# Score matmuls in pairs of heads over three PSUM banks, shared side banks, and both normalisations on GpSimd

### What is the reference?

```python
def attn(q, k, v, v_mask, Wq, Wk, Wv):
    wq, wk, wv = (heads(a @ W) for a, W in ((q, Wq), (k, Wk), (v, Wv)))   # (b, 16, s, 16)
    scores = einsum('bhqd,bhkd->bhqk', wq, wk) / sqrt(16)
    scores = scores - (1 - v_mask) * 1e9 - causal * 1e9
    return einsum('bhqk,bhkd->bhqd', softmax(scores), wv)

def ffn(x, Wg, W1, W2, W3):
    w = top2_softmax(x @ Wg)                                  # (b, s, 8)
    return sum(w[..., e:e+1] * ((silu(x @ W1[e]) * (x @ W2[e])) @ W3[e]) for e in range(8))

x = x + tanh(g_xattn) * attn(layernorm(x), ctx, ctx, mask, Wq, Wk, Wv)
x = x + tanh(g_ffn) * ffn(layernorm(x), Wg, W1, W2, W3)
```

### What does the change do?

The scores of two heads are computed at every even step. Their four matmuls alternate between partitions 0 to 63 and 64 to 127, and three banks take turns to hold the scores, so bank 5 goes from the queries to the scores. The side work shares two banks: context, keys, values and output rows in bank 6; input columns, queries, normalised columns and logits in bank 7. The output rows of a batch are therefore transposed and gated in two halves, at two steps each. Both normalisations move from VectorE to GpSimd, right behind its reciprocal square roots. The second normalisation's columns are transposed one step later.

```diff
-        ps_S = bank[0:2]
+        ps_S = (bank[0], bank[1], bank[5])
         ps_T = bank[2:4]
         ps_O = bank[4]
-        ps_XQ = bank[5]
-        ps_CK = bank[6]
-        ps_VL = bank[7]
-        ps_A = (ps_CK, ps_VL)
+        ps_CKAV = bank[6]
+        ps_XQNL = bank[7]
+
+        def score_bank(par, n):
+
+            return ps_S[(HEADS * par + n) % 3]
+
+        def ps_A(q_last, t):
+
+            return ps_XQNL if q_last and t == QT - 1 else ps_CKAV
...
-        VALUES_COPY = 11
-        RESIDUAL = 2
+        VALUES_COPY, NORMS2_COPY = 11, 13
+        ROWS_2 = 8
+        GATES, STATISTICS2 = (5, 7), 9
         OUTPUTS_PREV = {1: 2, 4: 3}
-        ROWS, NORMS2, LOGITS = 6, 12, 15
+        ROWS, NORMS2, LOGITS = 6, 13, 15
         OUTPUTS_NOW = {9: 0, 13: 1}
...
+            def normalise(q, src, mv, rs, dst, s_rstd, s_out):
+                pool.wait_ge(s_rstd, q + 1)
+                pool.sem_inc(passed_pool, 1)
+                for t in range(QT):
+                    pool.tensor_scalar(dst[:, t, :], src[:, t, :], mv[:, t, 0:1], rs[:, t:t + 1],
+                                       ALU.subtract, ALU.mult).then_inc(s_out, 1)
+
...
                     pool.tensor_tensor(ln_rs[:, :], ln_ve[:, :], neg_half[:, :], ALU.pow).then_inc(rstd1, 1)
+                    normalise(q, x_in, ln_mv, ln_rs, xn_b, rstd1, xn_made)
...
                     pool.tensor_tensor(ln2_rs[:, :], ln2_ve[:, :], neg_half[:, :], ALU.pow).then_inc(rstd2, 1)
+                    normalise(b - 1, x_res[1 - par], ln2_mv, ln2_rs, xn2_b, rstd2, xn2_made)
...
                             upper_queries(b + 1)
                         if n == VALUES_COPY:
                             copy_values(b + 1, 1 - par)
-                    if n == NORMS2 and prev:
...
-            def normalise(q, src, mv, rs, dst, s_rstd, s_out):
...
-                        out=probs[:, n % NSM, t, :], in0=ps_S[n % 2][:, t * S:(t + 1) * S], in1=penalty[b_par][:, t, :],
...
-            def gate_outputs(q):
-
-                dve.wait_ge(a_full, q + 1)
-                for t in range(QT):
-                    dve.reciprocal(recip[:, t, :], padded_heads(ps_A[t])[:, :, DEPTH]).then_inc(recip_made, 1)
-                dve.wait_ge(recip_made, QT * (q + 1))
-                for t in range(QT):
-                    dve.scalar_tensor_tensor(
-                        out=attn[:, t, :].rearrange("p (h d) -> p h d", d=DEPTH),
-                        in0=padded_heads(ps_A[t])[:, :, 0:DEPTH], scalar=gate_x[:, 0:1],
-                        in1=recip[:, t, :].unsqueeze(2).to_broadcast([P, HEADS, DEPTH]),
-                        op0=ALU.mult, op1=ALU.mult).then_inc(a_out, 1)
+            def gate_outputs(q, t, last=False):
+                rows_out = padded_heads(ps_A(last, t))
+                dve.wait_ge(a_full, QT * q + t + 1)
+                dve.reciprocal(recip[:, t, :], rows_out[:, :, DEPTH]).then_inc(recip_made, 1)
+                dve.wait_ge(recip_made, QT * q + t + 1)
+                dve.scalar_tensor_tensor(
+                    out=attn[:, t, :].rearrange("p (h d) -> p h d", d=DEPTH),
+                    in0=rows_out[:, :, 0:DEPTH], scalar=gate_x[:, 0:1],
+                    in1=recip[:, t, :].unsqueeze(2).to_broadcast([P, HEADS, DEPTH]),
+                    op0=ALU.mult, op1=ALU.mult).then_inc(a_out, 1)
 
             def copy_logits(q):
                 dve.wait_ge(l_full, q + 1)
                 dve.sem_inc(passed_dve, 1)
                 dve.tensor_copy(logits[:, bass.ds(QT * q, QT), :],
-                                ps_VL[:, 0:QT * E].rearrange("p (t e) -> p t e", e=E)).then_inc(l_out, 1)
+                                ps_XQNL[:, 0:QT * E].rearrange("p (t e) -> p t e", e=E)).then_inc(l_out, 1)
...
-                            normalise(b + 1, x_in, ln_mv, ln_rs, xn_b, rstd1, xn_made)
...
-                        if n == ROWS:
-                            gate_outputs(b - 1)
-                        if n == ROWS + RESIDUAL and not now:
+                        if n in GATES:
+                            gate_outputs(b - 1, GATES.index(n), last=not (now or nxt))
+                        if n == STATISTICS2 and not now:
 
                             dve.wait_ge(x_copied, b)
                             dve.wait_ge(a_out, FREE_A + QT * b)
                             dve.tensor_tensor(x_res[1 - par][:, :, :], x_res[1 - par][:, :, :], attn[:, :, :], ALU.add).then_inc(x2_made, 1)
-                        if n == ROWS + RESIDUAL:
+                        if n == STATISTICS2:
                             dve.wait_ge(x2_made, b)
                             dve.sem_inc(passed_dve, 1)
                             statistics(b - 1, x_res[1 - par], ln2_st, stats2)
-                        if n == ROWS + RESIDUAL + 1:
+                        if n == STATISTICS2 + 1:
                             variances(b - 1, ln2_st, ln2_mv, ln2_ve, stats2, aggr2, ve2)
-                        if n == ROWS + RESIDUAL + 2:
-                            normalise(b - 1, x_res[1 - par], ln2_mv, ln2_rs, xn2_b, rstd2, xn2_made)
                         if n == LOGITS:
                             copy_logits(b - 1)
...
-                    pe.matmul(ps_S[1][:, 0:S], ident[:, :], causal[:, 0, :], start=True, stop=True)
+                    pe.matmul(ps_S[2][:, 0:S], ident[:, :], causal[:, 0, :], start=True, stop=True)
...
-            def context_in(q, prev):
-                if prev:
-                    pe.wait_ge(a_out, QT * (q - 1))
+            def context_in(q, now):
+                if now:
+                    pe.wait_ge(v_out, q)
                 pe.wait_ge(loaded_c, 16 * (q + 1))
-                to_columns(ps_CK, c_in).then_inc(c_full, 1)
+                to_columns(ps_CKAV, c_in).then_inc(c_full, 1)
 
             def keys(q, dc):
                 pe.wait_ge(aranged, KC * KC)
                 pe.wait_ge(c_out, q + 1)
-                ins = project(ps_CK, wk_sb, cT, dc)
+                ins = project(ps_CKAV, wk_sb, cT, dc)
                 if dc == KC - 1:
                     ins.then_inc(k_full, 1)
 
-            def x_in_columns(q):
+            def x_in_columns(q, prev, now):
+                if prev:
+                    pe.wait_ge(l_out, q - 1)
+                elif now:
+                    pe.wait_ge(q_out, q)
                 pe.wait_ge(xn_made, QT * (q + 1))
-                to_columns(ps_XQ, xn_b).then_inc(x_in_full, 1)
+                to_columns(ps_XQNL, xn_b).then_inc(x_in_full, 1)
 
             def queries(q, dc):
                 pe.wait_ge(aranged, 2 * KC * KC)
                 pe.wait_ge(x_in_out, q + 1)
-                ins = project(ps_XQ, wq_sb, xT, dc)
+                ins = project(ps_XQNL, wq_sb, xT, dc)
                 if dc == KC - 1:
                     ins.then_inc(q_full, 1)
 
             def values(q, t, prev):
                 pe.wait_ge(loaded_wv, 16 * 2)
-                pe.wait_ge(c_out, q + 1)
+                pe.wait_ge(k_out, q + 1)
                 if prev:
-                    pe.wait_ge(a_out, QT * q)
+                    pe.wait_ge(a_out, FREE_A + QT * (q - 1))
                 for k in range(KC):
-                    ins = pe.matmul(ps_VL[:, t * D:(t + 1) * D], cT[:, k, t * P:(t + 1) * P], wv_sb[:, k, :],
+                    ins = pe.matmul(ps_CKAV[:, t * D:(t + 1) * D], cT[:, k, t * P:(t + 1) * P], wv_sb[:, k, :],
                                     start=k == 0, stop=k == KC - 1)
                 if t == QT - 1:
                     ins.then_inc(v_full, 1)
 
-            def scores(b, par, n):
+            def score_pair(b, par, n):
+
+
                 if n == 0:
                     pe.wait_ge(q_stacked, STACK * b + STACK - Q_POOL)
                     pe.wait_ge(k_stacked, STACK * b + STACK - K_POOL)
                     pe.wait_ge(q_stacked_pool, Q_POOL)
                     pe.wait_ge(k_stacked_pool, K_POOL)
-                pe.wait_ge(masked, HEADS * b + n + 1)
-                rows64, i = slice(64 * (n % 2), 64 * (n % 2) + 64), n // 2 % 4 * KC + n // 8
+                if (par, n) == (0, 0):
+                    pe.wait_ge(masked, HEADS * b + n + 2)
+                else:
+                    pe.wait_ge(masked, HEADS * b + n + 1)
+                i = n // 2 % 4 * KC + n // 8
                 for t in range(QT):
-                    ins = pe.matmul(ps_S[n % 2][:, t * S:(t + 1) * S], q_stack[par][rows64, i, t * P:(t + 1) * P],
-                                    k_stack[par][rows64, i, :], start=True, stop=True)
-                ins.then_inc(s_full, 1)
+                    for h in range(2):
+                        rows64 = slice(64 * h, 64 * h + 64)
+                        ins = pe.matmul(score_bank(par, n + h)[:, t * S:(t + 1) * S], q_stack[par][rows64, i, t * P:(t + 1) * P],
+                                        k_stack[par][rows64, i, :], start=True, stop=True)
+                        if t == QT - 1:
+                            ins.then_inc(s_full, 1)
 
             def transpose_probs(b, n):
```

(76 more changed lines are left out.)

### What did one profiled run look like?

One profiled execution on the slowest core, in us unless ns is written; L12 is line 12 of the kernel. 1 busy time (PEld: TensorE's weight loads), 2 busy tenths in 40 slices (PEclk: granted clock), 3 DMA queues, 4 the chain that ended last, 5 costly groups with the idle time before them and its releaser, 6 DMA issues.

```text
span 543.6 us, 9652 instructions
## 1 busy us (share of the span) xinstructions
PE 507.3 (93%) x2722; PEld 343.5 (63%) x2723; DVE 284.9 (52%) x934; ACT 236.7 (44%) x522; POOL 159.7 (29%) x159
## 2 busy tenths in 40 slices
PE   6579999999999999999888999999999999999981
PEld 5447577777777777766667466566556566556550
DVE  4047687878787878778694233223223323323330
ACT  2138667776778777788110222222222222222220
POOL 4320120202020211101145133443443443443422
PEclk9959899999999999999996999999999999999996
DMA  4969789797979796941100122232232232223221
GB/s 135 155 175 125 186 127 233 108 233 107 211 131 183 159 149 175 130 136 40 41 0 11 38 32 47 39 48 48 39 48 48 39 44 52 39 42 53 42 29 19
DMA packets 37416, 50.24 MB, mean 92 GB/s; under 512 B 4945, under 2 KB 24017, under 8 KB 37393
## 3 DMA queue, kind: packets, MB, share of 16 engines
q1 hardware_dynamic: 24752, 34.23, 33.7%
q0 software_dynamic: 7824, 11.15, 12.9%
q10 hardware_dynamic: 4816, 4.59, 2.9%
HBM read 23.73 MB, written 9.44 MB: 61 GB/s over the span
## 4 chain that ended last, share of the span: by engine, by line
PE 83%; DMA 6%; DVE 4%; issue 2%; SPq 2%; POOL 1%; ACT 0%; POOLq 0%; DVEq 0%; ACTq 0%
PE bank L1118 24%; PE bank L1134 11%; PE bank L984 11%; PE bank L972 9%; PE bank L924 7%; PE bank L998 5%; DMA q_stack<-q_parts 3%; PE bank L1127 3%; PE bank L918 3%; PE bank L958 2%; DMA out_rows<-y,scatter_row 2%; PE bank L1108 2%; PE bank L912 1%; SPq L285 1%; PE bank L1030 1%
## 5 line engine op out<-in xcount | busy, mean ns | idle before, releaser
L1118 PE MATMUL bank<-w_sb,rowsT 128*128 x312 | 147.3, 595 | 0.8 <-ACT rowsT L595 0.7
L517 ACT ACTIVATE probs<-probs,neg_max 128x256 f32<-128x256 f32 x256 | 115.0, 504 | 3.3 <-DVE neg_max L678 2.6
L678 DVE CUSTOM_DVE_ANT_0 probs<-bank,penalty 128x256 f32<-128x256 f32 x256 | 97.4, 418 | 34.1 <-PE bank L972 28.4
L875 DVE TENSOR_TENSOR hid<-bank,sig 128x512 f32<-128x512 f32 x39 | 27.0, 691 | 147.5 <-ACT sig L587 147.5
L455 POOL DMA_INDIRECT out_rows<-y,scatter_row x39 | 61.9, 1586 | 128.7 <-DVE y L882 119.7
L595 ACT ACTIVATE rowsT<-bank 128x256 f32<-128x256 f32 x39 | 14.9, 383 | 155.9 <-PE bank L1108 155.9
L1118 PEld LDWEIGHTS bank<-w_sb,rowsT 128*128 128x128 f32 x312 | 55.5, 190 | 43.1 <-issue 41.7
L984 PE MATMUL bank<-ident,probs 128*128 128x128 f32 x512 | 80.4, 281 | 0.0
L972 PE MATMUL bank<-k_stack,q_stack 64*128 64x256 f32 x256 | 64.8, 337 | 10.6 <-DMA q_stack<-q_parts 10.6
L1134 PE MATMUL bank<-w_sb,hidT 128*128 x312 | 73.7, 380 | 0.9 <-ACT hidT L591 0.9
L984 PEld LDWEIGHTS bank<-ident,probs 128*128 128x128 f32 x512 | 59.6, 143 | 20.2 <-issue 12.5
(11 more groups left out here) (135 smaller groups left out, 500.3 us busy)
## 6 DMA issues: line engine op xcount, KB each, us to landing
w_sb<-in_L_ffn_W SPq DMA_DIRECT2D x24, 512.0 KB, 7.0
q_stack<-q_parts SPq DMA_DIRECT2D x62, 128.0 KB, 5.0
k_stack<-k_parts SPq DMA_DIRECT2D x60, 128.0 KB, 5.4
out_rows<-x_res SPq DMA_DIRECT2D x8, 256.0 KB, 3.9
xn_rows<-xn_b SPq DMA_DIRECT2D x8, 256.0 KB, 5.4
c_in<-in_ctx ACTq DMA_DIRECT2D x7, 256.0 KB, 2.9
x_in<-in_x ACTq DMA_DIRECT2D x7, 256.0 KB, 6.7
mask_in<-in_mask_BxS_ik ACTq DMA_DIRECT2D x7, 128.0 KB, 6.9
```

Of the source, the lines that this page charges most:

```text
L517: ins = act.activation(probs[:, n % NSM, t, :], probs[:, n % NSM, t, :], ACT.Exp, bias=neg_max[:, n % NSM, t:t + 1], scale=-1.0)
L678: ins = dve.tensor_tensor_reduce(out=probs[:, n % NSM, t, :], in0=ps_S[n % 2][:, t * S:(t + 1) * S], in1=penalty[b_par][:, t, :], scale=1. ...
L1118: ins = pe.matmul(dst[par][:, :], rowsT[:, par, k * P:(k + 1) * P], w[:, bass.ds(e * (KC * H) + k * H, H)], start=k == 0, stop=k == KC - 1)
```

### What were the times without the change?

| what | value |
| --- | --- |
| time, median of 3 runs | 542.88 us (542.06 to 543.72) |
| profiled execution, its own time | 545.37 us |
| span of that execution | 543.6 us |
| busy share of the span: PE, PEld, DVE, ACT, POOL | 93%, 63%, 52%, 44%, 29% |
| chain that ended last: PE, DMA, DVE | 83%, 6%, 4% |
| score matmuls (L972) | 256, 64.8 us busy |
| in the chain of waits, two score matmuls, at 224.89 us | 0.43 us |
| `q_stack<-q_parts`, issue to landing, median | 5.0 us |

### What was predicted before the run?

TensorE was taken to bound the attention. Giving back 2.4 to 3.2 us a batch, less 0.8 us lost, leaves about 2 us over seven and a half batches, 15 us, hence 528 us, range 520 to 540.

### What happened to the run time?

Slower: a run takes 0.63% more time than it did.

The changed kernel took 546.45 us (median of 12 runs, 543.09 to 552.66), the kernel before 543.78 us beside it (12 runs). The ratio, which leaves out the changed kernel's one slow run, of 552.66 us, is 1.0063, 95% interval 1.0034 to 1.0092: slower by about 3.4 us, where 528 us had been forecast. The profiled execution has a span of 545.4 us, against 543.6 us before.

The account below looks back on a forecast made before the run.

Parts of the forecast that it names:

- The forecast gain: Attention scores on TensorE: pairing heads gives back 0.3 to 0.4 us a pair, 2.4 to 3.2 us a batch.
- The halves of the array overlap: Score matmuls: both 64-row halves work at once, so four weight loads, 0.58 us, limit a pair that cost 0.86 to 1.00.
- What is given back at the stacks: Query stacks before a batch's scores: the last lands less than 1 us ahead, so not all the gain stays.
- the loss term: Per batch, in attention: an estimated 0.8 us of the gain lost, leaving about 2 us.
- The normalisations on GpSimd: Four normalisations a batch leave VectorE (1.5 us a batch) for an idle GpSimd, keeping VectorE from becoming the limit.
- Shared banks "mostly inside slack": Side work in attention: sharing two banks adds waits, mostly inside slack; counted within the 0.8 us a batch lost.
- The strongest way to the other side: Attention: halves do not overlap, the shared-bank chain costs 1 us a batch, giving 550 us; slower by over 0.3% had 0.11.

### Why was the prediction wrong?

The prediction expected 528 us, from a gain of 2.4 to 3.2 us a batch on TensorE and 0.8 us of it lost. Measured were 546.45 us against 543.78 us (1.0063, 1.0034 to 1.0092).

**The main cause.** TensorE's gain was taken up by two waits, for the transfers of the query stacks and for GpSimd's normalisations. The query stacks of a batch, copied by DMA so that two heads share the 128 partitions, are eight transfers that take 5.1 us to issue, and the last lands 5 to 6 us after that. Already before, the next batch's first scores began 10.93 us after the first issue, with no wait and almost no slack. In the changed kernel it is 10.6 to 11.4 us in five batches, and 12.0 and 12.2 us in two in which the issues took longer. TensorE only arrives there earlier, and between 47 and 250 us it waits 11.9 us in all, up to 3.7 us at a time; for GpSimd it waits another 13.7 us. Behind the longer waits its clock falls as well (granted clock 0.50 over the 4 us from 86.82 us on). With four of the eight transfers left out, the changed kernel took 535.2 us (ratio 0.9879), and with the normalisations on VectorE as well 523.3 us (0.9663). With the normalisations on VectorE alone it took 546.9 us (1.0032): the waits for the stacks grew to 16.2 us, and the granted clock over 60 to 220 us fell from 0.96 to 0.91. The forecast gain exists, and both holds must go before all of it shows: the batches are then 25.6 to 26.3 us apart, against 28.8 us before.

Point by point:

- **The halves of the array overlap: right.** The prediction said that two heads' scores on different 64-row halves run at once, with the weight loads as the limit at 0.58 us a pair. They overlap even better: four matmuls take 0.50 us, the weight loads of four take 0.30 us, and the busy time of all scores fell from 64.8 to 33.8 us. The Trainium skill, "TensorE: Matmul & The Clock Gate", section "The mechanism", says that matmuls in tiles of different row groups overlap, and that a weight load overlaps matmuls in flight only when its row group differs. The trace agrees, at 0.50 us for four as for two before.
- **What is given back at the stacks: the step that failed.** The prediction saw that the last stack lands less than 1 us ahead of the scores, put the loss from this, the normalisations and the shared banks together at 0.8 us a batch, and still counted the gain of all eight pairs. But the pairs in the second half lie in parallel with a chain of 10.9 us that TensorE does not shorten. Nothing gained there could count. The changed kernel's five batches from 74.79 us on took 29.1 us on average, against 28.8 us before, so the loss term was not 0.8 us but the whole gain of 2.4 to 3.2 us. Three of them took 27.8 to 27.9 us; two even grew, to 31.4 and 30.4 us.
- **A wait is not only its own length.** The prediction had no term for the clock. TensorE, never idle before in these stretches, now stands ahead of each batch, and the granted clock behind it falls, to 0.72 over 118 to 122 us. By the kernel with half of the query transfers left out, whose batches take 26.7 us, the five batches lose 11.7 us: 7.4 us as waits at the first scores, and 4.3 us more, nearly all in the two batches with the lower clock (an estimate). In a kernel with the scores made one head at a time on the shared banks, a wait of 0.96 us was followed by 4 us of full work at 1.2 GHz, and that batch took 32.6 us instead of 29.0.
- **The normalisations on GpSimd: mis-sized.** The prediction called GpSimd idle and priced the move at nothing. GpSimd is idle, but one normalisation takes 1.22 us there, against 0.41 to 0.50 us on average on VectorE before, and TensorE waits for its result: 13.7 us in all between 47 and 250 us. It had 1.5 us a batch of VectorE to gain, which was not the limit. Moving them back was worth nothing that can be measured while the transfers capped the batch, and 12 us once half of them were left out (535.2 to 523.3 us). The Trainium skill, "GPSIMD Engine Reference", section "Engine selection", has GpSimd about twice as slow with two inputs and roughly at line rate with one. Here an operation with one tensor and two per-partition scalars took 2.5 to 3 times VectorE's time; the measurement decides.
- **Shared banks "mostly inside slack": wrong.** Without the pairs, and with the normalisations on VectorE, the shared banks and the output rows in two halves took 553.5 us (1.0196, 1.0125 to 1.0268). The store of the residual rows now leaves 0.5 us ahead of the query stacks and no longer 2.6 us. Both are issued in order by SyncE: before, its queue waited for the queries (12.8 us between 60 and 250 us), now it stands at the store until the residual is ready, and the stacks follow. That the residual comes later because its rows are gated in two halves is the likely reason, but the halves were not tried apart from the shared banks. Most of the cost is not waiting (2.7 us for the stacks, against 1.2 us before) but the work behind it at a lower clock (0.95 over 60 to 220 us, against 0.99).
- **The strongest way to the other side, to 550 us, named the wrong mechanism.** It had the halves of the array not overlap. They did, and the kernel was slower for the part of that story that spoke of the shared banks, and for the transfers.

Left open: what made the first issue of the stacks take over 1.8 us in the two long batches; why a wait of 0.28 us was followed by the lower clock and one of 0.26 us in the same kernel was not; and whether it was the fewer transfers' earlier landing or the lower DMA traffic that freed the first scores. After the last query stacks the changed kernel loses another 2.9 us up to the expert stage's routing table. GpSimd's normalisations are a part of that: with them on VectorE this stretch is 1.4 us shorter (67.2 against 68.5 us), and 6.0 us shorter where half of the query transfers are left out.

### What carries over to other kernels?

An engine that is busy for 100% of a stretch may still have a second chain that ends at the same moment; before counting a gain, measure the time from the issue of each transfer to its first reader, and count only what lies outside it. When a wait appears on TensorE where there was none, price the clock with it: batches that began with a wait of 0.28 and 0.96 us took 3.0 to 3.5 us longer than their neighbours. Before moving work to an idle engine, look at who waits for the result and price it on that engine with the same operands, not with a similar operation.

### What did the runs show of the hardware?

- Four fp32r score matmuls (64 rows, 128 columns, 256 moving) on alternating 64-row halves and two banks take 0.50 us, the same as two on one half; their four weight loads take 0.30 us, where two took 0.29 us.
- GpSimd takes 1222 ns for a subtract and multiply of 128x256 fp32 by two per-partition scalars, yet 405 ns for a multiply and add of 128x256 int32 by two constants. On VectorE the same normalisation of the inputs took 497 ns on average in the kernel before and 758 ns in the one that has the normalisations back on VectorE (both from 60 to 250 us); why is not known. From the changed kernel's groups of instructions on GpSimd, 60 to 250 us:

```profile
L389 POOL TENSOR_SCALAR xn_b<-x_res,ln_mv,ln_rs 128x256 f32<-128x256 f32 x14 | 17.0, 1222 | 1.5 <-POOL ln_rs L420 1.5
...
L400 POOL TENSOR_SCALAR key_pen<-mask_in 128x256 f32<-128x256 int32 x6 | 2.4, 405 | 0.0
```

- Idle time ahead of a batch did not always lower the clock: a wait of 0.99 us at 203.28 us left it at 1.00 over the 4 us that followed, one of 0.96 us at 116.72 us in the kernel with the scores one head at a time was followed by 0.50. In that kernel a wait of 0.28 us at 177.71 us was followed by 0.50 too, and one of 0.26 us at 148.61 us by 1.00.
- The time from the first issue of the eight query transfers to the first scores that wait for them moved little with what else was changed: 10.9 us at 193.40 us in the kernel before, 10.6 to 11.4 us in five batches of the changed kernel and 12.0 and 12.2 us in the two in which the first issue took over 1.8 us, and 10.6 to 11.5 us in all seven batches of the kernel with the store queued behind them.
- The changed kernel's runs spread over 543.09 to 552.66 us, those of the kernel before over 541.08 to 545.4 us. In the profiled run of the changed kernel, batches of 27.8 us and of 31.4 us stand side by side, with the clock at 1.00 and below.
